# Two-stream mixtures in halves, wide route transposes moved into the next block, single preparation steps between units

## The edit

The mixture of the first block is cut in halves: that of images 0 and 1 stands between the taps of the second half of the first convolution, that of images 2 and 3 between the taps of the first half of the second. Four matmuls on zeros go ahead of the first convolution, and the score products move one tap later. A route is turned by one transpose of 32 columns in place of four of 8, into bank 7 from the third block on, in the following block after its second `front`; the scratch in HBM is laid out by token tile, and a score load reads four pieces of 128 elements for each partition in place of one of 512. `scale` of a block's first unit comes two units later, with that of the second. On VectorE and ScalarE the steps of norm and route stand singly between chunks. The third mixture's route takes an exponential in place of a tanh and three operations. GpSimd splits four experts of the first mixture later than before (after `filt_act`, in place of `x2_ready`), the other four between its first units, and the load of the second mixture's weights moves behind the scores of the seventh unit.

```diff
+                    if n == E - 1:
+                        sp.wait_ge(s["w_split"], E)
+                        sp.dma_start(wa[:], dram["moe2"]).then_inc(s["moe2_loaded"], 16)
+                    sp.dma_start(scores_all[:, slot, :].rearrange("c (t p) -> c t p", p=C),
+                                 dram["rows"][m, 4 * h:4 * h + 4, e * C:(e + 1) * C].unsqueeze(0)
+                                 .to_broadcast([C, 4, C])).then_inc(s[f"scores{slot}_in"], 16)
...
-            x_ready(pool, 2, 1)
+            pool.wait_ge(s["filt_act"], 1)
             pool.wait_ge(s["moe1_loaded"], 16)
-            for e in range(E):
+            for e in range(EARLY):
                 split_expert(e, 1024)
+            pool.wait_ge(s["norm_lo"], 6)
             for n in range(E):
+                for e in range(EARLY + 2 * n, min(EARLY + 2 * n + 2, E)):
+                    split_expert(e, 1024)
                 add_part(n)
...
+            keep_clock(4, 7)
             pe.wait_ge(s["wb_split"], 1)
             conv33(0, xph, xpl, s["norm_hi"], s["norm_lo"], 0, s["bottom_done"],
-                   between={**{(0, 3 + b): lambda b=b: scores(b) for b in range(B)}, (1, 0): turn_max, (1, 1): spread_max})
+                   between={**{(0, 4 + b): lambda b=b: scores(b) for b in range(B)}, (1, 0): turn_max, (1, 1): spread_max,
+                            (1, 3): lambda: turn_bottom(0), (1, 5): lambda: sum_exp(0), (1, 6): lambda: mix(0)})
...
             conv33(1, xph, xpl, s["mix_hi"], s["mix_lo"], 0, s["out_conv_done"],
-                   between={(1, 2): lambda: center(1, 0), (1, 4): lambda: variance(1, 0)})
+                   between={(0, 2): lambda: turn_bottom(1), (0, 3): lambda: sum_exp(1), (0, 4): lambda: mix(1),
+                            (1, 2): lambda: center(1, 0), (1, 4): lambda: variance(1, 0)})
...
-                for t in range(4):
-                    last = pe.transpose(bank(6, E, C, t * C), wgt[:, (4 * h + t) * E:(4 * h + t + 1) * E], ident)
-                last.then_inc(s["route_turned"], 1)
+                pe.transpose(bank(6 if kb < 2 else 7, WIDE, C), wgt[:, WIDE * h:WIDE * (h + 1)], ident).then_inc(s["route_turned"], 1)
...
                 for j in range(E):
                     front(kb * E + j + 1)
                     if j == 0:
+                        if kb >= 2:
+                            turn_route(kb)
                         center(4, hh)
...
-                    elif j == 7:
-                        turn_route(nx)
                     back(kb * E + j)
                     if j == 0:
+                        if kb >= 2:
+                            pe.wait_ge(s["rows_ready"], kb + 1)
                         variance(4, hh)
... (ScalarE, blocks 1 and 2)
-                            if j == 6:
-                                high_part(5, hh)
+                        elif (j, f) == (7, 0):
+                            high_part(5, hh)
-                        elif (j, f) == (7, 3):
+                        elif (j, f) == (7, 3) and kb == 1:
+                            act.preload_act_table_set("gelu_and_others")
+                        elif (j, f) == (8, 0):
                             route_tanh(kb + 1)
-                            act.preload_act_table_set("gelu_and_others")
... (VectorE, blocks 1 and 2)
                     for f in range(4):
                         low(n, f)
-                        if (j, f) == (5, 2):
+                        if (j, f) == (1, 1) and kb == 2:
+                            keep_rows(2)
+                        elif (j, f) == (3, 0):
+                            pool_sums(4, hh)
+                        elif (j, f) == (3, 1):
+                            offset_inputs(hh)
+                        elif (j, f) == (5, 2):
                             gate_half(hh)
-                        elif (j, f) == (8, 2):
-                            keep_rows(kb + 1)
-                    scale(n - 1)
+                        elif (j, f) == (7, 0):
+                            norm_low(5, hh, 4 + nx + 1)
+                        elif (j, f) == (7, 1):
+                            route_start(nx)
+                        elif (j, f) == (8, 0):
+                            route_end(nx)
+                    if j == 2 and kb == 2:
+                        scale(n - 2)
+                    if j > 1 or kb == 1:
+                        scale(n - 1)
                     if j == 2:
-                        offset_inputs(hh)
+                        norm_half(4, hh)
...
                     elif j == 6:
                         norm_half(5, hh)
-                        norm_low(5, hh, 4 + kb + 2)
-                        route_start(kb + 1)
-                        route_pick(kb + 1)
                     elif j == 7:
-                        route_end(kb + 1)
+                        route_pick(nx)
```

More of the change, by code:

```diff
@@ L76 @@
 SLOTS = 4
+EARLY = 4
 LN_EPS = ["eps6", "eps5"] * 4
@@ L161, in metaformer @@
             hidl = sb("hidl", [C, 2, 4, 512], F32R, scope)
-            rows = sb("rows", [E, N], scope=scope)
+            rows = sb("rows", [WIDE, 2 * C], scope=scope)
             scores_all = sb("scores_all", [C, SLOTS, HALF], scope=scope)
@@ L276, in spread_scores @@
                 sp.wait_ge(s["rows_ready"], k + 1)
-                sp.dma_start(dram["rows"][m][:, h * HALF:(h + 1) * HALF], half(rows, h)).then_inc(s["rows_stored"], 16)
+                sp.dma_start(dram["rows"][m, 4 * h:4 * h + 4, :].rearrange("t (e p) -> (t e) p", e=E),
+                             rows[:, h * C:(h + 1) * C]).then_inc(s["rows_stored"], 16)
                 sp.wait_ge(s["rows_stored"], 16 * (k + 1))
@@ L281, in spread_scores @@
                     wait_count(sp, "scaled", n - SLOTS + 1)
-                    sp.dma_start(scores_all[:, slot, :], dram["rows"][m, n % E:n % E + 1, h * HALF:(h + 1) * HALF]
-                                 .to_broadcast([C, HALF])).then_inc(s[f"scores{slot}_in"], 16)
+                    e = n % E
+                    if n == E - 1:
[4 more added lines that the diff above has]
+                                 .to_broadcast([C, 4, C])).then_inc(s[f"scores{slot}_in"], 16)
             sp.dma_start(cst[:, 0:NORM_CONSTS], dram["consts"][:, 0:NORM_CONSTS]).then_inc(s["norm_consts_loaded"], 16)
@@ L466, in spread_max, with turn_bottom @@
                 pe.matmul(bank(6, cols=B, first=256), k("ones", B), mxd, start=True, stop=True).then_inc(s["max_spread"], 1)
+            def turn_bottom(h):
+                pe.wait_ge(s["bottom_biased"], h + 1)
+                if h == 0:
+                    pe.wait_ge(s["neg_max"], 1)
+                for t in range(4 * h, 4 * h + 4):
+                    last = pe.transpose(bank(6 + h, cols=C, first=t % 4 * C), bot[:, t * C:(t + 1) * C], ident)
+                last.then_inc(s["bottom_turned"], 1)
@@ new lines, in sum_exp, with mix @@
+            def sum_exp(h):
+                pe.wait_ge(s["exp_done"], 2 * h + 2)
+                pe.matmul(bank(2 * h, cols=2), k("ones"), es[:, 2 * h:2 * h + 2], start=True, stop=True).then_inc(s["exp_summed"], 1)
+            def mix(h):
+                pe.wait_ge(s["bottom_ready"], h + 1)
+                for b in (2 * h, 2 * h + 1):
+                    for par_ in range(2):
+                        for j in range(2):
+                            last = pe.matmul(bank(6 + h, cols=C, first=(b % 2) * PIX + par_ * C),
+                                             expo[:, b, j, par_::2], bot_t[:, 2 * b + j, :], start=(j == 0), stop=(j == 1))
+                    last.then_inc(s["mixed"], 1)
@@ L770, in _ @@
                 if j == 0:
+                    turn_route(3)
                     center(6, 0)
@@ L787, in _ @@
                 front(4 * E + j + 1)
-                if j == 1:
+                if j == 0:
+                    turn_route(4)
+                elif j == 1:
+                    pe.wait_ge(s["rows_ready"], 5)
                     variance(6, 1)
@@ L860, in _, with mix_high @@
                                accum_out=es[:, b:b + 1]).then_inc(s["exp_done"], 1)
-            bottom_bias(1)
-            for h in range(2):
+            def mix_high(h):
                 act.wait_ge(s["mix_added"], 2 * h + 2)
@@ L865, in _ @@
                                yp[:, 2 * h:2 * h + 2].rearrange("p b y x -> p (b y x)"), ACT.Copy).then_inc(s["mix_hi"], 1)
+            mix_high(0)
+            bottom_bias(1)
+            mix_high(1)
             norm(1, split=1)
@@ L909, in hidden, with route_exp @@
                 act.activation(sums, sums, func, bias=bias).then_inc(s["hidden"], 1)
+            def route_exp(kb):
+                h = kb % 2
+                act.wait_ge(s["exp_in"], kb + 1)
+                act.activation(ew[:, 32 * h:32 * h + 32], lg2[:, 32 * h:32 * h + 32], ACT.Exp).then_inc(s["exp_out"], 1)
             def route_tanh(kb):
@@ L938, in _ @@
             norm(3)
[L939 removed]
             for h in range(2):
                 high_part(3, h)
```

(97 more changed lines are left out.)

25 lines of the change are left out of this document (9 added, 16 removed).

## The computation

```python
# block 0, branch: attention over pixels between two 3x3 convolutions
sp_map = softmax(einsum('bnp,bpm->bnm', x_center, x_top))      # over all of (n, m) of an image
sp_map = einsum('bnm,bmc->bnc', sp_map, conv3x3(x, w_bottom))
x = x + conv3x3(x + sp_map, w_out)
# blocks 1, 2, 3: a dense mixture of 8 experts with the two best routed
logits = xt @ Wg
combine = weights of the two best experts of each token, 0 elsewhere
for e in range(8):
    out = out + combine[:, e:e + 1] * (act(xt @ W1[e] + b1[e]) @ W2[e] + b2[e])
# between the mixtures: layer norm, and a gate from pooled channels (block 2)
# or a thresholded saliency map (block 3), added to x
```

## The kernel as it stood

| | |
|---|---|
| time, median of 3 runs | 449.72 us (449.14 to 454.06) |
| profiled execution: its own time, its span | 454.66 us, 452.9 us |
| TensorE matmul busy (share of the span) | 402.8 us (89%) |
| ScalarE busy | 281.8 us (62%) |
| VectorE busy | 269.6 us (60%) |
| GpSimd busy | 159.7 us (35%) |
| mean granted TensorE clock, share of full speed | 0.95 |
| chain that ended last | PE 48%, ACT 27%, DVE 17%, issue 4%, DMA 2% |
| `wa` from HBM, 4,096 KB each, issue to landing | 15.5 us |

### Its profile

How to read it: one execution, slowest core, us unless ns; L and a number is a source line. 1 busy time by engine, 2 the same in 40 slices (tenths; PEclk the granted TensorE clock), 3 DMA queues, 4 the chain that set the end, 5 groups by cost and what they waited for, 6 DMA issues and landing times.

```text
span 452.9 us, 4966 instructions
## 1 busy us (share of the span) xinstructions
PE 402.8 (89%) x1601; PEld 285.4 (63%) x1603; DVE 269.6 (60%) x559; ACT 281.8 (62%) x504; POOL 159.7 (35%) x130
## 2 busy tenths in 40 slices
PE   6998979888799989999999859999799995979893
PEld 2466647543555668887777647776577673757672
DVE  0634135785343278566496684585856849475865
ACT  4231134764110377777796956997959987588682
POOL 4800000367970001322567645122124553332243
PEclk9979997999669989999999989999999999889998
DMA  8920000000017003211010004034031100311051
GB/s 297 420 74 0 0 0 2 1 0 1 0 46 326 0 1 106 82 49 48 30 40 25 0 1 118 24 79 154 0 103 39 46 2 0 117 47 25 2 170 63
DMA packets 10673, 28.75 MB, mean 63 GB/s; under 512 B 1079, under 2 KB 2231, under 8 KB 10392
## 3 DMA queue, kind: packets, MB, share of 16 engines
q1 hardware_dynamic: 10648, 28.43, 18.4%
HBM read 27.81 MB, written 0.62 MB: 63 GB/s over the span
## 4 chain that ended last, share of the span: by engine, by line
PE 48%; ACT 27%; DVE 17%; issue 4%; DMA 2%; POOLq 0%; SPq 0%; ACTq 0%; DVEq 0%; POOL 0%
PE ps L393 10%; PE ps L395 9%; PE ps L394 9%; ACT hidh L908 9%; ACT ps L909 8%; PE ps L400 3%; PE ps L570 2%; DVE hidl L1216 2%; ACT rstd L819 2%; PE ps L624 2%; ACT rstd L821 2%; PE ps L405 2%; PE ps L453 1%; DVE bot L1138 1%; ACT L957 1%
## 5 line engine op out<-in xcount | busy, mean ns | idle before, releaser
L1216 DVE TENSOR_TENSOR hidl<-ps,hidh 128x512 fp32r<-128x512 f32 x160 | 107.7, 688 | 65.0 <-ACT ps L909 64.8
L367 POOL TENSOR_TENSOR x<-x,parts 128x512 f32<-128x512 f32 x47 | 61.0, 1297 | 208.0 <-DVE parts L1226 113.1
L908 ACT ACTIVATE hidh<-ps,par 128x512 fp32r<-128x512 f32 x96 | 68.1, 710 | 31.5 <-PE ps L395 31.4
L393 PE MATMUL ps<-xh,wh_all 128*128 128x512 f32 x160 | 69.7, 436 | 5.6 <-DVE hidl L1216 3.3
L393 PE MATMUL ps<-hidh,wh_all 128*128 128x512 f32 (+1 forms) x162 | 69.1, 427 | 2.7 <-DVE hidl L1216 2.5
L909 ACT ACTIVATE ps<-ps,par 128x512 f32<-128x512 f32 x96 | 65.8, 685 | 0.0
L394 PE MATMUL ps<-hidh,wl_all 128*128 128x512 f32 (+1 forms) x162 | 64.0, 395 | 0.0
L395 PE MATMUL ps<-hidl,wh_all 128*128 128x512 f32 (+1 forms) x162 | 64.0, 395 | 0.0
L395 PE MATMUL ps<-xl,wh_all 128*128 128x512 f32 x160 | 64.0, 400 | 0.0
L394 PE MATMUL ps<-xh,wl_all 128*128 128x512 f32 x160 | 63.8, 399 | 0.0
L360 POOL TENSOR_TENSOR wl_all<-wa,wh_all 128x512 fp32r<-128x512 f32 x40 | 51.2, 1298 | 3.5
(11 more groups left out here) (228 smaller groups left out, 605.9 us busy)
## 6 DMA issues: line engine op xcount, KB each, us to landing
scores_all<-rows_scratch SPq DMA_DIRECT2D x48, 256.0 KB, 3.4
wa<-in_moe SPq DMA_DIRECT2D x2, 4096.0 KB, 15.5
wa<-in_moe SPq DMA_DIRECT2D x1, 2048.0 KB, 9.7
dft_x<-in_dft_x SPq DMA_DIRECT2D x1, 640.0 KB
dft_o<-in_dft_o SPq DMA_DIRECT2D x1, 640.0 KB
w<-in_w_bottom SPq DMA_DIRECT2D x1, 576.0 KB, 6.7
w<-in_w_out SPq DMA_DIRECT2D x1, 576.0 KB, 8.4
cst<-in_consts SPq DMA_DIRECT2D x1, 512.5 KB, 7.5
```

The lines of the kernel that those rows point to most:

```text
L367: pool.tensor_tensor(half(x, h), half(x, h), parts[:, n % 2, :], ALU.add).then_inc(s["state_added"], 1)
L393: pe.matmul(o, wh, xhi, start=start, stop=False)
L908: act.activation(hidh[:, n % 2, f, :], sums, func, bias=bias).then_inc(s["hidden_hi_act"], 1)
L1216: dve.tensor_tensor(hidl[:, n % 2, f, :], bank(sums_bank(n, f)), f32(hidh[:, n % 2, f, :]), ALU.subtract).then_inc(s["hidden_lo"], 1)
```

## Forecast, written ahead of the run

TensorE was taken to bound the kernel where the change acts, losing time standing still for chains of other engines. Seam 3.3, routes 8 and clock 1 us sum to about 12 us: 437.5 us, between 429 and 446 us.

## On the chip

The edit saved 3.5% of the run time.

The changed kernel takes 438.13 us in the median of five executions (433.28 to 438.82), the kernel before 454.06 us in five beside it: ratio 0.965, 95% interval 0.959 to 0.971. The profiled execution of the changed kernel is the shortest of the five.

A forecast was written before the change was run, and what follows sets the result against it.

The forecast's parts named there:

- another 0.5 us at most, not counted: Key stage: GpSimd's later splitting frees VectorE's chain a little, 0.5 us at most, left out of the sum.
- 8 us kept of 15: Routed mixtures: turning routes behind the next block's second `front` removes 11 us waiting and 4 us slower clock; 8 us kept.
- I had warned of `low` and of ScalarE: Mixtures: routing operations ahead of `low` on VectorE and a busy ScalarE keep TensorE from running ahead, so 8 us stay.
- The seam of the convolutions: 3.3 us: Between the two convolutions, 37.21 to 44.21 us: TensorE's standing still in the mixture's chain mostly goes, saving some 3.3 us.
- The clock from 20 to 30 us: 1 us: From 20 to 30 us a granted clock of 0.66 costs 3.4 us; four matmuls on zeros may prevent it, counted 1 us.
- The way to a slower kernel, late scores: Later blocks: score store and load, 1.45 and 3.42 us, begin in the block needing them; TensorE might wait for both.
- the price of 455 us: Whole kernel's time if TensorE waited for score store and load in every later block and the 8 us were lost.

## Looking back

### Why the prediction came out, and where its steps failed

The time was forecast at 437.5 us and measured at 438.13 us, but that the two agree is luck. The forecast took about 12 us off a median of 449.72 us. Beside the changed kernel the kernel before took 454.06 us, and the gain was 15.9 us: a base 4.3 us too low and a gain forecast 3.7 us too small cancel.

The gain has two main causes of about equal weight. GpSimd's later splitting of the first mixture's experts, made alone in the kernel before, gave 7.1 us (447.76 us against 454.85 us); the prediction named it and counted it at nothing. The changes to the three routed mixtures, made alone, gave 7.8 us (447.02 us against 454.85 us), near the forecast of 8 us, but not for the reason given.

- **The stage of keys and filters: "another 0.5 us at most, not counted" for GpSimd's later splitting. Measured: 9.8 us in the profiles, the most of any stage.** The stage took 31.3 us before and 21.5 us after. With the splitting alone moved in the kernel before, it took 21.5 us; with the splitting alone put back into the changed kernel, 30.9 us. I had read GpSimd's work as off the critical path, since nothing waits for it there. Its cost is on VectorE: beside it, operations on two elements took 0.78 to 1.19 us instead of 0.22, and one on 49x196 elements 1.29 instead of 0.35. They release TensorE, which stood idle for 2.97 us and then ran at a clock of 0.50, the 1.2 GHz level, to 131 us or so. The page before shows the sign in its slices: in the two where the clock stands at 6, the lowest of the span, GpSimd stands at 9 and 7 tenths (the eleventh and twelfth):

```profile
POOL 4800000367970001322567645122124553332243
PEclk9979997999669989999999989999999999889998
```

The Trainium skill, page "SBUF — State Buffer", section "Who interferes with whom", states that a VectorE instruction with two SBUF inputs and a GpSimd instruction that reads SBUF exclude each other for the whole instruction, while one with at most one SBUF input, outside the two-port modes, does not contend. The traces agree for two of the operations: the product of two SBUF operands was slowed, the reduction out of PSUM took 0.68 us either way. The operations on two elements, with one tensor and a scalar for each partition, were slowed too; by which of these cases, no run here separates. So that the splitting slows VectorE is shown, and that it does so at the SBUF ports is argued.

- **The shares of that 9.8 us.** Up to the diagonal of the key sums the stage was 3.5 us longer before (13.6 against 10.1 us from the second block's addition), on VectorE's operations with the clock at 1.00 nearly throughout. The other 6.3 us lie behind it, mostly at the low clock. But holding the clock up with matmuls on zeros beside the splitting gave back only 2.7 us in the stage, for its later operations then fell beside GpSimd's last experts, one group taking 3.00 us instead of 0.81; and 1.6 us of that were lost in the next stage, where the clock fell after all. The two shares don't add up to the whole; taking GpSimd away takes both.

- **The mixtures: 8 us kept of 15, from 11 us of waits for the route and 4 us of slower clock behind them. Measured: 5.9 us in the changed kernel, 7.6 us in the stage with the mixtures changed alone.** The size is near, the reasoning half wrong. The part that failed is the waits: that for the route fell from 12.3 to 1.3 us, as forecast, but TensorE's waits in the mixtures were 24.6 us before and 24.4 us after, so none was saved. What came is the clock: it cost 8.9 us in the mixtures before and 3.5 us with the mixtures changed alone, as 3.4 us behind two waits for the route and 1.7 us behind a wait for an addition to `x` went, and 1.7 us came behind a new wait of 2.89 us for the differences. Another 1.7 us went in the first unit, where ScalarE's load of its activation table no longer stands ahead of the first matmul: not a part of the route at all, and not in the prediction. The rest of the 7.0 us by which TensorE's busy time fell is close to what 18 fewer transposes save (one for a route, 0.27 us, instead of four in 0.60 us). I had warned of `low` and of ScalarE as what would take the gain, and the waits for the differences indeed rose, from 5.8 to 9.0 us. The waits for the inputs of the offsets and the saliency rose from 0.8 to 8.2 us and were not in the prediction: single steps put behind the next unit's differences wait with these for ScalarE's table loads and roots. With these inputs put back whole behind the norm, the waits were 3.0 us, and the mixtures 3.9 us shorter in the trace. Of the 8.2 us, 1.6 are another matter: at the second saliency the inputs stand whole in the changed kernel too, and there VectorE waited for a score load of 5.57 us.

- **Given back by the later splitting.** With the splitting put back the mixtures took 2.3 us less than in the changed kernel, and moving it alone in the kernel before made them 1.4 us longer. The late load of the second weights stands in both kernels of the first pair, so there the late experts are the difference. About 1.7 of the 2.3 us are the clock in the first unit: it fell to about 0.6 for 4 us in the changed kernel, beside GpSimd's fifth and sixth expert, and stayed at 1.00 with the splitting put back. Why it fell is not shown.

- **The seam of the convolutions: 3.3 us. Measured: about 1.2 us where the slow stretch stands on both sides** (first branches of 60.3 to 61.1 us in the three kernels with the old seam, 59.4 and 59.7 us in two with the new one), the zeros' matmuls within it. The term was mis-sized: the chain's row of 2.17 us holds 16 of the mixing matmuls, and the timeline has 32 records of them in 4.04 us, all of which stay TensorE's work.

- **The clock from 20 to 30 us: 1 us for the chance that four matmuls on zeros hold it.** The slow stretch costs about 3.3 us (a first branch of 59.4 or 59.7 us against 56.1 or 56.2). It was there in the three profiles of kernels with the old seam. With the new seam it was there in two profiles with these matmuls and absent in two, and absent in the one without them, whose median is 437.11 us. So, as far as one profile of each kernel tells, it is not the zeros that decide. That the stretch is among what separates the changed kernel's profiled execution from its four longer ones is likely, but not shown, since those have no trace.

- **The way to a slower kernel, late scores, came only in small part.** The score loads became slower, 5.0 us instead of 3.4 in the median, VectorE waited 5.5 us for them in the mixtures instead of 2.0, and two of them stand on the chain that ended last (5.57 and 5.47 us) where one stood before (3.42 us). TensorE's waits that follow from it are the 1.6 us above and 1.1 us for a scaled part; the 8 us were not lost. Nor does the price of 455 us follow from its rows: 4.87 us for store and load in each of the three blocks whose route moved is 14.6 us, which with the 8 us lost gives about 460 us.

### What to carry to other kernels

An engine that nobody waits for can still be the cost of a stage: look for another engine's operations that are far too long for their size (here 0.8 to 1.2 us for two elements), see what runs beside them, and move that work to a stage where the slowed engine has room. When a wait on the path is moved, sum all of the bounding engine's waits in the stage before and after; here 11 us of one wait went and about as much of others came, and the gain was in the time that TensorE spent at its lower clock. And split a forecast by stages against the trace even when the total agrees.

### What the runs showed of the hardware

The granted clock fell to about half in stretches without an idle time of TensorE right ahead of them that the records show: in the kernel before it was 0.52 from 22 us on, after 8 us of TensorE busy throughout at 1.00; and in the kernel without the zeros it was 0.50 from 112 us on, behind waits of at most 0.4 us in that stage once the norm was done, and behind a run of small products (16 of 49 columns). It stood at full speed in other executions of the same instructions, and the second case cost that stage 3.0 us (24.5 against 21.5 us).

The broadcast load of one unit's scores, 256 KB in all, took 3.4 us in the median as pieces of 2,048 bytes and 5.0 us as pieces of 512 bytes; the packets of the execution rose from 10,673 to 29,298 at the same 28.75 MB.
